# A graph network's second node stage, taken into the edge loop that scatters rows

## The chip, the cores and the metric

The kernel runs on one core of one Trainium2 chip. The metric is device time in microseconds (us) of one execution. TensorE (PE) multiplies matrices, VectorE (DVE) and ScalarE (ACT) work elementwise, GpSimd (POOL) issues the indirect DMAs, SyncE (SP) issues most of the plain ones.

## The reference

Two graph layers over N = 12500 nodes of 128 features and 212500 edges sorted by `dst`, each behind a layer norm and a relu, with a residual:

```
h = relu(layernorm(x));  x = x + L0(h)      # GAT-like, segment sum by dst
h = relu(layernorm(x))
e = concat(h[src], h[dst], edge_attr)       # 3 x 128 features of each edge
m = relu(e @ W_weight + b_weight) * sigmoid(e @ W_gate + b_gate)
x = x + segment_sum(m, src)                 # L1: summed by src
```

## The kernel before

Edges are taken in 208 groups of 1024 (8 rows `j` of 128). Everything is float32 but for one-hot matrices and for values split into three bfloat16 parts. The program is one order of instructions for each engine, written out by hand; semaphores tie the engines together, and each engine works in its own order only.

1. *First node stage*: 25 tiles of 512 nodes give the table of layer 0.
2. *By-dst loop*: rows gathered by POOL with indirect DMAs; layer 0's sums by `dst` are added to `x1` in HBM. The same loop finds `pos`, the place of each edge in the order by `src`.
3. *Second node stage* (`nodes(1)` on each engine): all of `x1` is read again in 25 tiles, normalised, turned on PE, multiplied by the first 256 rows of both weights, and stored as `table_a` (the part by `src`, 256 columns) and `table_b` (the part by `dst` with the bias, 256 columns). On DVE a counting step (L1520 to L1538) that the last loop needs stands ahead of it.
4. *Scatter loop* (L596, L855, L1073, L1583): for each group, PE turns the 1024 edge rows (`turn_edges`), multiplies them by `w_edge`, and adds the rows of `table_b` by one-hot products. The table rows of a group lie in a window of 128 nodes, loaded by SP into one of four slots `nodes_w`; ACT and DVE split them into three bfloat16 parts (`first_part`, `first_rest`, `second_part`, `third_part`). ACT moves the result to one of four `rows` slots (`evict_rows`), and POOL writes its 8 x 128 rows to `parts` in HBM, in `src` order, with 8 indirect DMAs (L606). A `rows` slot is free again when its DMAs have landed (`placed`).
5. *By-src loop*: `parts` read back in order, `table_a` rows added by windows, the gate applied, sums by `src` added to HBM.
6. *Last*: four partial sums are added up.

What sets the order around the change: POOL may issue group q's DMAs when ACT has moved its rows (`part_up`) and DVE has its indices (`sidx_up`); ACT and DVE may fill slot q when the DMAs of group q-4 have landed; PE may write a PSUM bank of group q+1 when ACT has emptied it of group q.

Of the kernel before, what the change touches and what calls it, by code (L numbers as in the profile page):

```python
# [5 lines left out]
P = 128  # L6
F = 128
HEADS, HD = 4, 32
J = 8
GE = J * P  # L10
# [25 lines left out]
def gnn_kernel(nc, x, src, dst, edge_attr, W, a, W_weight, b_weight, W_gate, b_gate, out):  # L36
# [16 lines left out]
    GC = G + U  # L53
    TAIL = (G + 1) * GE - E
    KH = 2 * G + 4
    ZERO = -(-N // GU // 2) * 2
# [4 lines left out]
    with ExitStack() as ctx:  # L61
# [9 lines left out]
        def dram(name, shape, dt=F32):  # L71
# [9 lines left out]
        table_b = dram("table_b", [N + P, 2 * F])  # L81
# [109 lines left out]
        ab = rows[:].rearrange("p s j f -> p s (j f)")[:, :, 0:2 * C * 2 * F].rearrange(  # L191
            "p s (h c f) -> p s h c f", h=2, c=C)
# [35 lines left out]
        consts, weights, w_ps, w_sb = sem("consts"), sem("weights"), sem("w_ps"), sem("w_sb")  # L228
        edges_in = sem("edges_in")
        prep_dve, prep_diag, prep_ps = sem("prep_dve"), sem("prep_diag"), sem("prep_ps")  # L230
        real_up, turned, idx_up = sem("real_up"), sem("turned"), sem("idx_up")
        hist_hot, hist_ps, hist_up, total_ps = sem("hist_hot"), sem("hist_ps"), sem("hist_up"), sem("total_ps")
        first_up, first_ps = sem("first_up"), sem("first_ps")
        counted_up, counted_ps = sem("counted_up"), sem("counted_ps")
# [6 lines left out]
        node_tp, node_ht, node_ps, half_up = sem("node_tp"), sem("node_ht"), sem("node_ps"), sem("half_up")  # L241
        node_out, scores_dve, scores_up = sem("node_out"), sem("scores_dve"), sem("scores_up")

        a_first, a_second, b_first, b_second = sem("a_first"), sem("a_second"), sem("b_first"), sem("b_second")
# [24 lines left out]
        part_act, part_dve = sem("part_act"), sem("part_dve")  # L269
        placed = sems("placed", U)  # L270
# [45 lines left out]
        def slot_rounds(s, layer):  # L316
            return layer * (T // XU + (1 if s == 0 else 0))
# [4 lines left out]
        def _(sp):  # L322
# [17 lines left out]
            def load_nodes(layer, t, i, s):  # L340
                sp.wait_ge(node_xd, layer * T + t + 1)
                sp.wait_ge(node_xn, layer * T + t + 1)
                sp.dma_start(xt[0:used(t), s].rearrange("p c f -> p (c f)"),
                             node_rows(x1 if layer else x, t)).then_inc(x_in[s], 16)

            def nodes(layer):
                with sp.Fori(0, T // XU) as i:
                    for s in range(XU):
                        load_nodes(layer, XU * i + s, i, s)
                load_nodes(layer, T - 1, T // XU, 0)  # L350
                sp.wait_ge(nodes_done, layer + 1)
# [52 lines left out]
            for s in range(U):  # L404
                load_edges(s, s, GE)
# [1271 lines left out]
```

## Time and profile before

| | us |
|---|---|
| median of three runs | 5400.2 (5396.41 to 5405.28) |
| the profiled execution, its own time | 5401.1 |
| its span, first to last instruction | 5399.5 |
| second node stage, end of the by-dst loop to the first scatter | 134.4 |
| scatter loop, first scatter to 4483.0, where the by-src loop begins | 2126.1 |

Over the whole span PE is busy 71%, POOL 67%, DVE 61%, ACT 38%; these are averages over stages of different make, so the profile is read stage by stage: which engine runs without a gap there, and what the others wait for. A row's time is from the span's start; in a view by stretch, counts stand in brackets and PEclk is the granted clock as a share of the full one. A record in the timeline merges neighbours of one line; float32 products on PE leave two records each.

### The profile page before, as it was taken

Reading aid. Unit: us, or ns where it says so; the run is one execution under the profiler, and the core shown is the slowest. Engines: PE = TensorE matmul, PEld = TensorE weight load, DVE = VectorE, ACT = ScalarE, POOL = GpSimd, SP = SyncE. Lnnn points to the kernel's source line nnn. Section 1 sums busy time; section 2 is a strip of 40 time slices with the busy share of each in tenths; the row PEclk is TensorE's granted clock in tenths of the full one; section 3 lists DMA queues with packets and bytes.
Section 4 is the critical chain, followed back from the end, with each engine's and each line's share of the span. In section 5 each row is a group of like instructions: output and inputs, shape, how many; then the busy total and the mean of one; then the engine's idle time right before and its main releaser. Section 6 shows DMA issues by size and latency. Waiting matters only on the chain.

```text
span 5399.5 us, 118475 instructions
## 1 busy us (share of the span) xinstructions
PE 3818.9 (71%) x32741; PEld 3024.3 (56%) x33107; DVE 3301.6 (61%) x7367; ACT 2040.9 (38%) x4548; POOL 3636.7 (67%) x3908
## 2 busy tenths in 40 slices
PE   6666666555565655797777888777778876888882
PEld 4455555555555555465556666655566654666662
DVE  7998777777777777752222222222222226999996
ACT  4122222222222222453333333333333335788882
POOL 5777777777777777357777777777777774444441
PEclk9888888888888888899999999999999998999996
DMA  5333333333333333565555555555555558999998
GB/s 162 99 81 81 75 78 76 76 78 76 76 78 76 75 78 76 165 219 171 169 167 167 166 166 171 167 167 167 169 167 167 167 161 267 321 322 320 322 325 309
DMA packets 458000, 866.31 MB, mean 160 GB/s; under 512 B 122766, under 2 KB 276056, under 8 KB 457700
## 3 DMA queue, kind: packets, MB, share of 16 engines
q1 hardware_dynamic: 215031, 439.00, 26.3%
q0 software_dynamic: 177312, 379.95, 24.6%
q10 hardware_dynamic: 65620, 46.95, 2.7%
q8 instruction: 12, 0.20, 0.0%
q14 instruction: 25, 0.20, 0.0%
HBM read 558.92 MB, written 313.00 MB: 161 GB/s over the span
## 4 chain that ended last, share of the span: by engine, by line
POOL 43%; issue 20%; DMA 16%; DVE 8%; PE 7%; ACT 4%; POOLq 1%; SPq 1%; ACTq 1%; DVEq 0%
POOL parts L606 18%; POOL rows L588 13%; POOL gat L588 13%; DMA parts<-rows,sidx 8%; DMA rows<-parts 6%; ACT rows L1067 2%; DVE gat L1612 2%; PE ps L669 1%; PE ps L727 1%; DVE msg L1620 1%; PE ps L848 1%; PE ps L890 1%; PE ps L851 1%; PE ps L903 1%; DVE msg L1460 1%
## 5 line engine op out<-in xcount | busy, mean ns | idle before, releaser
L606 POOL DMA_INDIRECT parts<-rows,sidx x1664 | 1617.1, 972 | 518.7 <-issue 458.7
L769 PE MATMUL ps<-msg,to_node 128*128 128x128 f32 x3328 | 612.7, 360 | 746.0 <-DVE msg L1460 746.0
L848 PE MATMUL ps<-w_edge,gat 128*128 128x256 f32 x3328 | 1056.5, 401 | 0.9 <-DVE hot L1552 0.9
L769 PEld LDWEIGHTS ps<-msg,to_node 128*128 128x128 f32 x3328 | 567.0, 265 | 767.8 <-issue 767.8
L588 POOL DMA_INDIRECT gat<-table,sidx x832 | 793.6, 954 | 260.5 <-issue 258.0
L588 POOL DMA_INDIRECT rows<-table,sidx x832 | 792.9, 953 | 253.6 <-issue 250.6
L1067 ACT ACTIVATE rows<-ps 128x512 f32<-128x512 f32 x832 | 454.0, 600 | 1330.7 <-DMA parts<-rows,sidx 1284.1
L1570 DVE COPY rows<-srcf 128x8 f32 (+1 forms) x208 | 40.4, 194 | 1432.8 <-DMA parts<-rows,sidx 1432.7
L851 PE MATMUL ps<-hot,to_edge 128*128 128x256 bf16 x4992 | 854.1, 282 | 0.0
L1039 ACT ACTIVATE earlier<-ps,less_three 128x512 bf16<-128x512 f32 x416 | 263.4, 684 | 1202.1 <-PE ps L778 1179.2
L851 PEld LDWEIGHTS ps<-hot,to_edge 128*128 128x128 bf16 x4992 | 506.9, 102 | 290.9 <-issue 33.5
L848 PEld LDWEIGHTS ps<-w_edge,gat 128*128 128x128 f32 x3328 | 542.8, 202 | 74.2 <-ACT rows L1067 45.9
L714 PE MATMUL ps<-tail,ident_b 128*128 128x512 bf16 x472 | 197.5, 437 | 494.4 <-DVE hot L1552 278.9
L1360 DVE TENSOR_SCALAR to_edge<-ps,iota_p 128x1024 bf16<-128x1024 f32 x417 | 534.1, 1281 | 1.7 <-PE ps L714 1.7
L1612 DVE TENSOR_TENSOR gat<-ps,rows 128x1024 f32<-128x1024 f32 x416 | 489.6, 1218 | 9.8 <-PE ps L890 8.2
L890 PE MATMUL ps<-nodes_w,to_edge 64*128 64x256 f32 x3328 | 424.3, 395 | 2.6 <-ACT to_edge L1097 1.8
L1032 ACT ACTIVATE hot_t<-ps 128x512 bf16<-128x512 bf16 x416 | 225.8, 594 | 429.5 <-issue 288.1
L890 PEld LDWEIGHTS ps<-nodes_w,to_edge 64*128 64x128 f32 x3328 | 308.6, 189 | 69.3 <-issue 29.3
L714 PEld LDWEIGHTS ps<-tail,ident_b 128*128 (+1 forms) x836 | 51.6, 99 | 474.1 <-issue 377.7
L903 PE MATMUL ps<-msg,to_node 128*64 128x128 f32 x3328 | 229.4, 280 | 94.3 <-ACT xn L1109 91.2
L633 POOL DMA_DIRECT2D x<-xn x104 | 85.7, 824 | 250.9 <-ACT xn L1109 155.0
L1620 DVE SCALAR_TENSOR_TENSOR msg<-gat,ea 128x1024 f32<-128x1024 f32 x208 | 253.2, 1218 | 0.0
(233 smaller groups left out, 6909.7 us busy)
## 6 DMA issues: line engine op xcount, KB each, us to landing
rows<-parts SPq DMA_DIRECT2D x208, 1028.0 KB, 7.5
ea<-in_edge_attr SPq DMA_DIRECT2D x422, 256.0 KB
nodes_w<-table_b SPq DMA_DIRECT2D x208, 128.0 KB
parts<-rows,sidx POOLq DMA_INDIRECT x1664
nodes_w<-table_a SPq DMA_DIRECT2D x416, 64.0 KB, 5.1
gat<-table,sidx POOLq DMA_INDIRECT x832
rows<-table,sidx POOLq DMA_INDIRECT x832
x1w<-x ACTq DMA_DIRECT2D x208, 64.0 KB
```

Of the source, the lines that this page charges most:

```text
L588: nc.gpsimd.indirect_dma_start(out=fetched(s)[:, j * TW:(j + 1) * TW], out_offset=None, in_=table0, in_offset=bass.IndirectOffsetOnAxis(ap ...
L606: nc.gpsimd.indirect_dma_start(out=parts, out_offset=bass.IndirectOffsetOnAxis(ap=sidx[:, s, j:j + 1], axis=0), in_=rows[:, s, j, :], in_o ...
L769: mmi = pe.matmul(out_ps, to_node[:, s % 2, j * P:(j + 1) * P], msg[:, s % 2, j * F:(j + 1) * F], start=(j == 0), stop=(j == J - 1))
L848: pe.matmul(z, eat[:, s % 2, j // 4, (j % 4) * P:(j % 4 + 1) * P], w_edge[:], start=True, stop=False)
L851: mmi = pe.matmul(z, to_edge_h[s % 2][:, j * P:(j + 1) * P], b_parts[:, s, part, :], start=False, stop=(part == 2))
L890: mmi = pe.matmul(ps[:, 4 + u // 2 * 2 + a, (u % 2) * 2 * F:(u % 2 + 1) * 2 * F], to_edge[a * H:(a + 1) * H, s % 2, u * P:(u + 1) * P], no ...
L903: mmi = pe.matmul(ps[a * H:(a + 1) * H, 2 + a, 0:F], by_src[:, s, u, a, :], msg[:, s % 2, at:at + F], start=(u == 0), stop=(u == J // 2 - 1))
L1039: nc.scalar.activation(earlier[:, 4 * h:4 * h + 4, :].rearrange("p j e -> p (j e)"), ps[:, 3 + 3 * h, :], ACT.Relu, bias=less_three[:]).th ...
L1067: nc.scalar.activation(rows[:, s, 2 * k:2 * k + 2, 0:2 * F], ps[:, 4 + k, :].rearrange("p (j f) -> p j f", j=2), ACT.Copy).then_inc(part_u ...
L1360: return nc.vector.tensor_scalar(to, spread.rearrange("p b n -> p (b n)"), iota_p[:], None, ALU.is_equal)
L1612: nc.vector.tensor_tensor(pre[:, s % 2, 4 * h:4 * h + 4, :].rearrange("p (a j) f -> p a j f", a=2), ps[:, 4 + 2 * h:6 + 2 * h, :].rearrang ...
L1620: nc.vector.scalar_tensor_tensor(msg[:, s % 2, :].rearrange("p (j f) -> p j f", j=J), pre[:, s % 2, :, 0:F], 0.0, sig[:, s % 2], ALU.max, ...
```

## The change

There is no second node stage and no `table_b`. In the scatter loop SP loads each group's window of 128 rows from `x1` itself; the engines normalise it, turn it, multiply it by `w_nodes` (256 columns) and add the bias, three groups ahead of its use. In every second group they do the same to a block of 121 nodes for `table_a` (104 blocks over 208 groups), and SP stores that block. The first three windows are made ahead of the loop. The edge rows are turned in two halves through one PSUM bank (bank 2), so that bank 3 is free for the nodes. On DVE the counting step moves behind the scatter loop, and the copy that waits for a free `rows` slot moves from the middle of a group's step to its end. `turn_sources` and `source_products` do on PE for a block what `turn_window` and `window_products` do for a window; `window_out` and `source_out` are ACT's relu of what was turned, `window_root` and `source_root` the square roots of the variances. The diff, cut to the loop and what stands ahead of it on DVE:

```diff
@@ SP
+            def load_window(n, g, s):
...
+                sp.wait_ge(part_dve, 2 * n + 1)
...
+                sp.dma_start(nodes_w[:, s, 0:F], x1[bass.ds(first, P), :]).then_inc(bw_in[s], 16)
...
+            def load_step(s, q, turn, i, edges, g=None):
+                at = U * i + s if g is None else g
+                if there(g, 5):
+                    load_window(q + 5, at + 5, (s + 1) % U)
+                if s % 2 == 1:
+                    store_sources(turn, i, s // 2)
+                    if there(g, U):
+                        load_sources(turn + 1, i + 1, s // 2)
+                sp.wait_ge(z1_up, 4 * (q + U + 1))
+                sp.sem_inc(past_waits, 1)
+                load_edges(at + U if there(g, U) else s, s, edges)
@@ PE
-            nodes(1)
+            def turn_window(s, n, sources):
...
+                pe.wait_ge(win_norm, n + 1)
+                pe.wait_ge(win_up, n + 1)
+                pe.wait_ge(src_up, sources + 1)
+                pe.transpose(ps[:, 3, 0:F], nodes_w[:, s, F:2 * F], ident[:]).then_inc(node_tp, 1)
...
+            def window_products(n):
+                pe.wait_ge(node_ht, T + n + 1)
+                pe.matmul(ps[:, 3, F:3 * F], ht[:, 0, 0:P], w_nodes[:, 2 * F:4 * F], start=True,
+                          stop=True).then_inc(node_ps, 1)
...
+            def scatter_step(s, q, f, i, turn, g=None):
+                following = turn if s < U - 1 else turn + 1
+                if there(g, 1):
+                    turn_half((s + 1) % U, q + 1, following, 0)
                 pe.wait_ge(to_edge_up[1], f + 1)
                 spread_rel(1, i, s + 1)
+                if there(g, 3):
+                    turn_window((s + 3) % U, q + 3, 2 * turn + (s + 1) // 2)
                 pe.wait_ge(part_act, 2 * q + 2)
-                pe.wait_ge(part_dve, 2 * q + 2)
+                pe.wait_ge(part_dve, 2 * q + 10)
                 pe.wait_ge(ea_t, 2 * q + 4)
...
+                edge_products(s, q, 0)
+                if there(g, 3):
+                    window_products(q + 3)
+                edge_products(s, q, 1)
+                if there(g, 1):
+                    turn_half((s + 1) % U, q + 1, following, 1)
+                edge_products(s, q, 2)
+                if s % 2 == 0:
+                    turn_sources(2 * turn + s // 2, q + (3 if g is None else min(3, G - 1 - g)))
+                edge_products(s, q, 3)
+                if s % 2 == 0:
+                    source_products(2 * turn + s // 2)
@@ ACT
+            def scatter_step(s, q, turn, g=None):
+                if there(g, 1):
+                    evict_turned(s + 1, q + 1, 0)
+                if there(g, 2):
+                    first_part((s + 2) % U, q + 2)
+                if there(g, 3):
+                    window_out(q + 3)
+                if there(g, 2):
+                    second_part((s + 2) % U, q + 2)
+                act.wait_ge(placed[s], 16 * J * turn + 32)
+                evict_rows(s, q, 0)
+                evict_rows(s, q, 1)
+                if there(g, 1):
+                    evict_turned(s + 1, q + 1, 1)
+                evict_rows(s, q, 2)
+                if s % 2 == 0:
+                    source_out(2 * turn + s // 2)
+                evict_rows(s, q, 3)
+                if s % 2 == 0:
+                    source_rows(s // 2, 2 * turn + s // 2, turn)
+                elif there(g, 1):
+                    source_root((s + 1) // 2 % 2, 2 * turn + (s + 1) // 2)
+                if there(g, 5):
+                    window_root((s + 1) % U, q + 5)
@@ DVE
+            def window_scale(s, n):
+                dve.wait_ge(node_std, T + n + 1)
+                nc.vector.reciprocal(rstd[:, s, 0:1], std[:, s, 0:1]).then_inc(node_rstd, 1)
+                dve.wait_ge(node_rstd, T + n + 1)
+                nc.vector.tensor_scalar(nodes_w[:, s, F:2 * F], nodes_w[:, s, 0:F], mv[:, s, 0, 0:1], rstd[:, s, 0:1],
+                                        ALU.subtract, ALU.mult).then_inc(win_norm, 1)
...
+                if there(g, 2):
+                    third_part((s + 2) % U, q + 2)
+                if there(g, 3):
+                    window_bias((s + 3) % U, q + 3)
+                if there(g, U):
+                    window_scale(s, q + U)
+                if s % 2 == 0:
+                    source_scale(s // 2, 2 * turn + s // 2)
+                elif there(g, 1):
+                    source_stats((s + 1) // 2 % 2, 2 * turn + (s + 1) // 2, turn if s < U - 1 else turn + 1)
+                if there(g, 5):
+                    window_stats((s + 1) % U, q + 5, turn + (1 if s < U - 1 else 2))
+                dve.wait_ge(placed[s], 16 * J * turn + 32)
...
+            with dve.Fori(0, passes) as w:
+                windows(1, w, w + 1)
+                relative(1, dst_of(0), 0, 0)
+                dve.wait_ge(spread_up[1], w * G + w + 1)
+                by_node(to_edge_h[0]).then_inc(to_edge_up[1], 1)
+                for g in range(U):
+                    window_stats(g, w * G + g, w * GU)
+                source_stats(0, 2 * w * GU, w * GU)
+                for g in range(U):
+                    window_scale(g, w * G + g)
+                window_bias(0, w * G)
+                first_rest(0, w * G)
+                window_bias(1, w * G + 1)
+                third_part(0, w * G)
+                first_rest(1, w * G + 1)
+                window_bias(2, w * G + 2)
+                third_part(1, w * G + 1)
+                window_stats(0, w * G + U, w * GU + 1)
```

PE in the scatter loop before, from the spreading of a group's places to its second bank (`gat` is the turned edge rows, `hot` the three parts of the window, `to_edge` the one-hot matrix):

```order
L714 ISA [waits to_edge_up1]
L714 MATMUL ps<-tail,ident_b 128x512 x2
L841 ISA
L843 REGISTER_ALU [waits part_dve,part_act]
L845 ISA [waits ea_t]
L848 MATMUL ps<-w_edge,gat 128x256 [waits part_up]
L851 MATMUL ps<-hot,to_edge 128x256 x3
L848 MATMUL ps<-w_edge,gat 128x256
L851 MATMUL ps<-hot,to_edge 128x256 x3
L845 REGISTER_ALU
L848 MATMUL ps<-w_edge,gat 128x256 [waits part_up]
L851 MATMUL ps<-hot,to_edge 128x256 x3
```

The same place of PE now, up to the second bank (`nodes_w` holds the normalised window, `ht` its turned relu):

```order
L832 ISA [waits win_up,win_norm]
L833 MATMUL ps<-ident,nodes_w 128x128 [waits src_up]
L869 ISA
L870 REGISTER_ALU [waits part_act]
L871 REGISTER_ALU [waits part_dve]
L852 ISA [waits ea_t]
L855 MATMUL ps<-w_edge,gat 128x256 [waits part_up]
L857 MATMUL ps<-hot,to_edge 128x256 x3
L855 MATMUL ps<-w_edge,gat 128x256
L857 MATMUL ps<-hot,to_edge 128x256 x3
L836 REGISTER_ALU
L837 MATMUL ps<-w_nodes,ht 128x256 [waits node_ht]
```

A transpose with three waits stands ahead of the first bank, and a product that waits for ACT's relu behind it. On PE now, the end of an even group's step and the start of the next one:

```order
L842 REGISTER_ALU
L843 REGISTER_ALU [waits src_norm]
L844 MATMUL ps<-ident,xn 128x121 [waits win_up]
L852 REGISTER_ALU
L855 MATMUL ps<-w_edge,gat 128x256 [waits part_up]
L857 MATMUL ps<-hot,to_edge 128x256 x3
L855 MATMUL ps<-w_edge,gat 128x256
L857 MATMUL ps<-hot,to_edge 128x256 x3
L848 MATMUL ps<-w_nodes,ht 121x256 [waits src_ht]
L823 ISA [waits ea_in2]
L825 MATMUL ps<-ident,ea 128x128 [waits ea_t]
```

Before, the last bank's products were followed at once by the next group's transposes; now `src_ht`, a relu that ACT does behind three of its evictions, is waited for between them. On DVE in the scatter loop before, the part of a group's step from the wait for a free slot on:

```order
L1570 REGISTER_ALU [waits placed0]
L1570 COPY rows<-srcf 128x8
L1572 REGISTER_ALU
L1573 TENSOR_TENSOR sidx<-shift,dump 128x8 [waits dve1]
L1575 ISA
L1545 ISA [waits part_dve]
L1546 ISA [waits bw_in2]
L1547 TENSOR_TENSOR hot_t<-nodes_w,hot 128x256 [waits part_act]
L1577 REGISTER_ALU
L1578 REGISTER_ALU [waits spread_up1]
L1360 TENSOR_SCALAR to_edge<-ps,iota_p 128x1024 [waits z1_up]
L1551 REGISTER_ALU
```

And on DVE now, from the third part to that wait:

```order
L1611 TENSOR_TENSOR hot<-hot_t,hot 128x256 [waits part_act]
L1586 TENSOR_TENSOR nodes_w<-ps,bias 128x256 [waits node_ps]
L1579 RECIPROCAL rstd<-std 128x1 [waits node_std]
L1581 TENSOR_SCALAR nodes_w<-nodes_w,mv,rstd 128x128 [waits node_rstd]
L1596 REGISTER_ALU
L1597 RECIPROCAL rstd<-std 121x1 [waits src_std]
L1598 REGISTER_ALU
L1600 TENSOR_SCALAR xn<-xt,mv,rstd 121x128 [waits src_tp,scores_dve]
L1572 BN_STATS stats<-nodes_w 128x6 [waits bw_in3]
L1573 REGISTER_ALU
L1575 BN_AGGR mv<-stats 128x2 [waits node_dve]
L1647 COPY rows<-srcf 128x8 [waits placed2]
```

The wait for the slot now stands behind all that is new in the step: seven instructions in this, an even group's, step.

## Rows read from the trace of the kernel before

**Rows 1.** Busy by stretch: length, PE, PEld, DVE, ACT, POOL, PEclk, DMA share, GB/s.
```profile
2222.50:2356.86 134.36, 112.05 (x344) 56.37 (x346) 104.42 (x445) 77.57 (x211) 26.67 (x51) 0.89 0.75 258
2356.86:4483.00 2126.14, 1630.82 (x10205) 1257.98 (x10359) 580.11 (x2071) 758.52 (x1656) 1617.12 (x1664) 0.94 0.54 167
4483.00:5399.50 916.50, 713.49 (x7488) 542.47 (x7488) 829.02 (x862) 652.27 (x1665) 349.20 (x420) 0.93 1.01 319
```

**Rows 2.** The page's costliest groups: line, operation, count, busy, idle before and releaser.
```profile
L606 POOL DMA_INDIRECT parts<-rows,sidx x1664 | 1617.1, 972 | 518.7 <-issue 458.7
```

**Rows 3.** POOL's timeline around the first scatter: start, length, what, idle before.
```profile
2344.29 0.52 POOL L562 DMA_DIRECT2D table_a<-rows  x1
2356.86 1.05 POOL L606 DMA_INDIRECT parts<-rows,sidx  x1 [12.05 <-issue]
2358.21 1.00 POOL L606 DMA_INDIRECT parts<-rows,sidx  x1 [0.30 <-issue]
```

**Rows 4.** ACT's timeline, first eviction of two neighbouring groups while slots are free.
```profile
2355.05 0.60 ACT L1067 ACTIVATE rows<-ps 128x512 f32<-128x512 f32 x1
2362.44 0.60 ACT L1067 ACTIVATE rows<-ps 128x512 f32<-128x512 f32 x1 [0.95 <-PE ps L851]
```

**Rows 5.** The timeline in the middle of the loop: ACT and PE.
```profile
3308.36 1.09 ACT L1067 ACTIVATE rows<-ps 128x512 f32<-128x512 f32 x2 [6.39 <-DMA parts<-rows,sidx]
3310.80 0.38 PE L714 MATMUL ps<-tail,ident_b 128*128 128x512 bf16 x1 [2.66 <-DVE hot L1552]
```

**Rows 6.** PE's timeline in the loop, at full clock.
```profile
2354.85 0.60 PE L848 MATMUL ps<-w_edge,gat 128*128 128x256 f32 x2
2355.28 0.49 PE L851 MATMUL ps<-hot,to_edge 128*128 128x256 bf16 x3
...
2359.42 1.04 PE L834 MATMUL ps<-ident,ea 128*128 128x128 f32 x8
2360.51 0.38 PE L714 MATMUL ps<-tail,ident_b 128*128 128x512 bf16 x1
```

**Rows 7.** Lines of the node stage: ns of one, min/median/max, and shapes.
```profile
L1255 DVE BATCH_NORM_STATS2 stats<-xt x200: 260/277/296, 15.8 to 2329.3; 128x6 f32<-128x128 f32 x100
L1260 DVE BATCH_NORM_AGGREGATE mv<-stats x200: 147/150/184, 16.8 to 2329.9; 128x2 f32<-128x6 f32 x100
L1267 DVE RECIPROCAL rstd<-std x50: 144/169/180, 18.9 to 2331.8; 128x4 f32<-128x4 f32 x50
L1272 DVE TENSOR_SCALAR xn<-xt,mv,rstd x100: 331/341/368, 19.5 to 2332.4; 128x128 f32<-128x128 f32 x100
L1280 DVE TENSOR_TENSOR rows<-ps,bias x50: 389/424/426, 2246.1 to 2342.3; 128x256 f32<-128x256 f32 x50
L961 ACT ACTIVATE std<-mv,eps x50: 282/297/298, 18.5 to 2330.1; 128x4 f32<-128x4 f32 x50
```

**Rows 8.** POOL's indirect DMAs alone (busy, count): beside the histogram; two stretches of L606.
```profile
115.00:178.00 63.00, 48.73 (x47) 1.00 0.50 165
...
2356.90:2438.50 81.60, 62.40 (x64) 1.00 0.62 186
2438.50:4440.00 2001.50, 1523.59 (x1569) 0.95 0.55 167
```

**Rows 9.** The timeline early in the scatter loop, DVE and POOL at one moment.
```profile
2383.71 0.42 DVE L1547 TENSOR_TENSOR hot_t<-nodes_w,hot 128x256 f32<-128x256 f32 x1 [2.25 <-ACT hot L1054]
2383.81 1.17 POOL L606 DMA_INDIRECT parts<-rows,sidx  x1 [0.30 <-issue]
```

**Rows 10.** DVE's timeline: the counting step's start, the first tile's statistics.
```profile
2223.00 0.74 DVE L1520 COPY ends_of<-total 32x8 f32<-32x8 f32 x4
...
2234.87 0.88 DVE L1255 BATCH_NORM_STATS2 stats<-xt 128x6 f32<-128x128 f32 x4 [1.08 <-DMA xt<-x]
```

**Rows 11.** Timeline at the loop's end: DVE's last instruction there, and SP's first load behind it.
```profile
4443.71 0.36 DVE L1343 TENSOR_SCALAR start_src<-start_src 128x420 f32<-128x420 f32 x1
...
4483.37 0.43 SPq L443 DMA_DIRECT2D rows<-parts  x1
```

More of the change, by code:

```diff
@@ L189, in gnn_kernel @@
         to_edge_b = to_edge[:, 0, :].bitcast(BF16)[:, 0:GE]
[L191 to L192 removed]
+        x_src = [xt[0:AB, k, 0, :] for k in range(2)]
+        n_src = xn[0:AB, 0, 0, :]
+        a_rows = msg[0:AB, 1, 0:2 * 2 * F].rearrange("p (k f) -> p k f", k=2)
         flat_gat = gat[:].rearrange("p s f -> p (s f)")
@@ L716, in spread_rel @@
                 mmi.then_inc(spread_up[phase], 1)
-            nodes(0)
+            node_turned(0, 0)
+            for s in range(XU):
+                node_turned(s + 1, (s + 1) % XU)
+                node_products(s, s)
+            turn_ids()
+            limits()
+            with pe.Fori(0, T // XU - 1) as i:
+                for s in range(XU):
+                    t = XU * (i + 1) + s
+                    node_turned(t + 1, (s + 1) % XU)
+                    node_products(t, s)
+            node_products(T - 1, 0)
             pe.wait_ge(node_out, T + 1)
@@ new lines, in node_step @@
+            def node_step(t, i, s, ahead=3):
+                turned_out(t + 1, s + 1)
+                if ahead >= 2:
+                    normalise(t + 2, (s + 2) % XU)
+                if ahead >= 3:
+                    root(t + 3, (s + 3) % XU)
+                outs(t, i, s)
+            for k in range(3):
+                root(k, k)
+                if k > 0:
+                    normalise(k - 1, k - 1)
+            turned_out(0, 0)
+            for s in range(XU):
+                node_step(s, 0, s)
@@ L1011, in nodes @@
+            ids_out()
+            with act.Fori(0, T // XU - 2) as i:
                 for s in range(XU):
-                    step(T - 1 - XU + s, T // XU - 1, s, ahead=min(3, XU - s))
-                outs(layer, T - 1, T // XU, 0)
-            nodes(0)
+                    node_step(XU * (i + 1) + s, i + 1, s)
+            for s in range(XU):
+                node_step(T - 1 - XU + s, T // XU - 1, s, ahead=min(3, XU - s))
+            outs(T - 1, T // XU, 0)
             act.wait_ge(x_copied, 16 * LAST)
@@ L1091, in _ @@
+                for k in range(2):
+                    turn = act.snap(w * GU + GU - 2 + k)
+                    for s in range(U):
+                        scatter_step(s, U * turn + s, turn, G - 2 * U + U * k + s)
             act.wait_ge(windows_known, 2)
```

618 lines of the change are left out of this document (284 added, 334 removed).

## Prediction

> **What bounds the kernel now.** I read the busy time by stretch first, then the costliest groups by line, then the timeline at both ends and in the middle of the scatter loop. By stretch [rows 1] two pieces matter: the node stage, 134.4 us from the end of the by-dst loop to the first scatter, with PE, DVE and ACT taking turns, and the scatter loop, 2126.1 us. In the loop POOL shows 1617 us busy of 2126 and PE 1631, so by shares PE would be the bound. The groups say otherwise: the 1664 indirect DMAs take 972 ns each, and the idle time ahead of them is nearly all "issue", time that waits for nothing [rows 2]; the second one starts 0.30 us behind the first's end [rows 3], and 1664 x (0.972 + 0.30) = 2117 us is the loop. POOL issues without a break, 10.2 us a group.
>
> How fast the other engines could go is seen in the first groups, while slots are free: ACT's first evictions of neighbouring groups start 7.39 us apart [rows 4]. In the middle of the loop the same line waits 6.39 us for DMAs of the group that held the slot four groups before, and PE sits idle 2.66 us [rows 5]. POOL needs that slot's new rows only three groups later, some 29 us. So PE, ACT and DVE have 10.2 - 7.4 = 2.8 us to spare in each group, and lateness of one group does not reach POOL; only a mean pace above 10.2 us would.
>
> **What is removed, and what stands in its place.** The 134.4 us are not all saved. The first window cannot be read before it lands. On SP its load stands where the first tile's load stood, behind the same eight loads of edge rows, and that tile's statistics began at 2234.87 after a wait for the DMA [rows 10]. The counting step, from 2223.00 to 1.08 us before that, 10.8 us, is moved away [rows 10], but it only covered this wait (its place is taken by the loop's own start on DVE), so I take 2234.9 as the start of the new chain. From there, with durations of the node stage [rows 7] and PE's in the loop [rows 6]:
> - statistics of four windows and one block: 5 x (0.277 + 0.150) and some 0.1 of hand-over each, 2.6 us;
> - scaling four windows: 4 x (0.169 + 0.341 + 0.06) = 2.3 us, the first window's turn beside it;
> - three windows, each a round of bias 0.42, first part (the bias's shape) 0.42, relu 0.30 (the small ACT row), product 0.43, and four hand-overs of 0.1: 2.0 us, three times 6.0 us. The product of 256 float32 columns is the distance from a `w_edge` product to the next line, 2355.28 - 2354.85 = 0.43 us, and a transpose 1.09 / 8 = 0.14 us [rows 6];
> - group 0 on PE: half the edge rows 0.55, spreading 0.4, a window 0.14, the first bank 1.5, a window's product 0.43: 3.0 us;
> - DVE's end of the step, which now has the indices last: bias 0.42, two scalings 1.1, statistics 0.43, copy and indices 0.4: 2.4 us;
> - POOL's start behind its release: first eviction's end 2355.65 to 2356.86, 1.2 us [rows 3, 4].
>
> Sum 17.5: the first scatter at 2252.4 instead of 2356.86, **104.5 us earlier**. Bounds: were PE at half clock (PEclk is 0.89 in that stretch [rows 1]), its 4.9 us there are twice as long, 2257; were half of the rounds hidden in each other, 2248. So 100 to 109 us.
>
> **What the loop gets.** PE: a transpose and a product for each group and half as many for the blocks, 1.5 x 0.57 = 0.86 us, 7.39 + 0.86 = 8.25. New waits stand in PE's order: the window's product for ACT's relu, the block's for a relu behind three evictions, the next window for the block's copy. Behind each stand that group's products, for which ACT's evictions wait, and POOL only far behind. Their cost is not in the trace: nothing, where the relu is done beside a bank's 1.5 us of products, up to an eviction of 0.60 and a relu of 0.30 for each, 1.8 us for the two groups that share a block. I take 0.5 us a group, between these ends: 8.75. With the clock of the loop, 0.94 [rows 1], some 9.3. DVE: bias 0.42, scaling 0.51, statistics 0.43 and half the latter two again, 1.8 us on 580 / 208 = 2.8; ACT: 1.5 roots and relus of 0.30 and half a copy of 0.42, 1.1 us on 758 / 208 = 3.6 [rows 1, 7]. All stay under 10.2 us, so I cost this work at nothing: POOL's issue hides it. Without that cover each 0.1 us a group costs 21 us. SP gets two block DMAs in every second group, an issue of about 0.43 us each [rows 11], ahead of edge rows that are needed three groups later. The bytes rise by some 30 KB a group (windows of half the width, a block in and out) on 1.7 MB (167 GB/s x 10.2 us), with the DMA engines at 0.54 [rows 1].
>
> The counting step goes behind the loop on DVE. There DVE had its last instruction at 4443.71, and the by-src loop began at 4483.37 [rows 11]: 10.8 us fit into 39.7. Uncovered they would cost 10.8.
>
> **What could touch POOL itself.** The length of POOL's instruction is not quite free of DVE. Beside the histogram, where DVE runs two-input instructions back to back, it is 48.73 / 47 = 1.037 us; in the first groups of the scatter loop 62.40 / 64 = 0.975, in the rest 1523.59 / 1569 = 0.971 [rows 8]. One DMA that began 0.10 us after DVE's subtraction of two SBUF tensors took 1.17, 0.20 longer [rows 9]. The Trainium skill, page "SBUF — State Buffer", section "Who interferes with whom", has GpSimd and VectorE share a port pair: an instruction with two SBUF inputs holds off GpSimd's reads, and a `tensor_scalar` from SBUF to SBUF in its two-port mode blocks GpSimd outright; it infers that `tensor_tensor` leaves descriptor generation alone. Rows 8 and 9 agree with the sharing and not with that inference, since the instruction that lengthened the DMA was a `tensor_tensor`.
>
> The loop keeps its two subtractions of 0.42 us a group and gets 1.5 scalings of 0.34. Lower end: nothing, as in the loop now. Upper end: two new meetings of 0.20 in every group, 0.4 x 208 = 83 us, possible because DVE's steps follow the DMAs' landings and so meet POOL in the same phase each time. I take the first groups' excess, 0.004 us a DMA, since there the phases drift: 1664 x 0.004 = 7 us.
>
> **Sum**, against the profiled execution's 5401.1: - 104.5 + 0 + 7 = 5303.6. The median of the runs shown is 0.9 lower: **5303 us**, 1.8% faster.
>
> **Rivals.**
> 1. *POOL's DMAs grow longer.* For it: rows 8 and 9, and more DVE work in a fixed phase. Against: the two subtractions in each group cost nothing in the loop now. One meeting of 0.20 a group gives 42 us, 5338; two give 83, 5379. By the page's rule a `tensor_scalar` blocks for its whole length; with 0.34 of [rows 7] for each of 1.5, that is 0.51 a group, 106 us, 5402. Chance 0.14, of which 0.02 for the last.
> 2. *The compute pace becomes the bound, and the kernel is slower.* The place is PE's order: with one PSUM bank for nodes, each window's transpose waits for the copy of the block before it, and that for PE's own product behind ACT's evictions. It decides from 10.2 + 104.5 / 208 = 10.7 us a group. If every new hand-over is exposed (three a group of about 0.9) the pace is 8.25 + 2.7 = 11.0, + 0.8 x 208 = 166 us: 5462. For it: PE has no other work to take up while it waits. Against: 1.5 us of products stand between each cause and its wait, and a slower PE is also an idle one less, with slots 29 us ahead. Chance 0.05; a pace of 10.3 to 10.6, 5320 to 5385, another 0.04.
> 3. *The change doesn't bring the scatter forward as it says*: SP's window loads or the chain of three windows take twice as long, 17.5 us more, 5320; or table blocks hold up the loop's end. For it: many engines in turn, none measured in this order. Against: PE, DVE and ACT are otherwise empty there. Chance 0.05.
>
> **Chances and range.** My forecast has 0.72, with its own range 5288 to 5325 (first scatter 2248 to 2257, POOL's term 0 to 15). The measurement tells 0.2%, 11 us, from no change. Slower by more than that is rival 2's slow part, 0.05; within it, the edge of rivals 1 and 2, 0.03; faster 0.92. The range goes up through one and two meetings a group of rival 1: 5285 to 5380.
>
> **What would show it.** Right: the first indirect DMA of the scatter near 2252, its mean still near 0.971 with 0.30 between, 10.2 us a group; ACT's line still waiting for the slot's DMAs, less than the 6.39 us of now, PE's idle under 2.66; the last scatter 104 us earlier and the rest shifted. Wrong: POOL waiting for ACT's rows or DVE's indices at group starts (rival 2), L606 above 0.98 us (rival 1), a first scatter behind 2265 (rival 3).

## The result and the profile after

The kernel after takes 5306.2 us (median of 4 runs, 5304.1 to 5310.0), the kernel before 5402.7 beside it: a ratio of 0.9824, 95% interval 0.9807 to 0.9841. The forecast was 5303, in a range from 5285 to 5380.

The stretches of the profiled execution, which took 5309.96 us (columns as in [rows 1]):

```profile
2222.50:2252.61 30.11, 15.62 (x63) 10.01 (x64) 17.40 (x62) 8.63 (x22) 0.00 (x0) 0.60 0.38 87
2252.61:4389.50 2136.89, 1875.05 (x11279) 1438.55 (x11277) 962.51 (x3509) 950.49 (x2372) 1627.77 (x1664) 0.92 0.56 169
4389.50:5308.10 918.60, 712.25 (x7488) 543.55 (x7488) 831.44 (x862) 652.66 (x1665) 348.73 (x420) 0.94 1.01 318
```

The stage of 134.36 us has become one of 30.11; the scatter loop is 10.8 us longer than in [rows 1], the rest 2.1. In the loop PE's busy time rose by 244 us, DVE's by 382, ACT's by 192, and of these 818 us only 10.7 show in POOL's busy time and 10.8 in the length of the loop. From the execution's 5401.1 to 5309.96: first scatter 104.2 us earlier, from the first scatter to the last 10.4 more (2133.2 against 2122.8), behind it 2.7 more.

POOL at the first scatter, and its group (the answer to [rows 2, 3]; the idle time holds the 40.8 us ahead of the first one):

```profile
2252.61 1.01 POOL L616 DMA_INDIRECT parts<-rows,sidx  x1 [40.81 <-DVE sidx L1650]
2253.93 0.99 POOL L616 DMA_INDIRECT parts<-rows,sidx  x1 [0.30 <-issue]
```
```profile
L616 POOL DMA_INDIRECT parts<-rows,sidx x1664 | 1627.8, 978 | 547.2 <-issue 451.3
```

POOL's issue still sets the loop: 0.30 us between two of them, whoever is named ahead of them. But the mean of one is 978 ns, not 972.

ACT's first evictions while slots are free (the answer to [rows 4]), three groups:

```profile
2248.82 0.60 ACT L1102 ACTIVATE rows<-ps 128x512 f32<-128x512 f32 x1 [0.35 <-PE ps L857]
2257.42 0.60 ACT L1102 ACTIVATE rows<-ps 128x512 f32<-128x512 f32 x1 [0.27 <-PE ps L857]
2265.42 0.58 ACT L1102 ACTIVATE rows<-ps 128x512 f32<-128x512 f32 x1
```

Two groups, one with a block and one without, take 16.6 us, 8.3 each (7.39 before). In the middle of the loop (the answer to [rows 5]) ACT still waits for the slot's DMAs, and PE's idle time is now at the block's product:

```profile
3300.06 1.09 ACT L1102 ACTIVATE rows<-ps 128x512 f32<-128x512 f32 x2 [4.06 <-DMA parts<-rows,sidx]
...
3312.34 1.13 PE L848 MATMUL ps<-w_nodes,ht 128*121 128x256 f32 x2 [1.97 <-ACT ht L1085]
```

What lengthens POOL's instruction is seen where two of them stand beside DVE (timeline, start and length):

```profile
2831.15 0.42 DVE L1606 TENSOR_TENSOR hot_t<-nodes_w,hot 128x256 f32<-128x256 f32 x1 [2.03 <-ACT hot L1094]
2831.19 1.22 POOL L616 DMA_INDIRECT parts<-rows,sidx  x1 [0.30 <-issue]
2831.49 1.28 DVE L1409 TENSOR_SCALAR to_edge<-ps,iota_p 128x1024 bf16<-128x1024 f32 x1
...
2832.68 0.42 DVE L1611 TENSOR_TENSOR hot<-hot_t,hot 128x256 bf16<-128x256 f32 x1
2832.72 1.22 POOL L616 DMA_INDIRECT parts<-rows,sidx  x1 [0.30 <-issue]
```

Each subtraction starts 0.04 us ahead of POOL's instruction and ends 0.38 behind its start; POOL's takes 0.25 longer. Call that a meeting, and what POOL's instruction takes above 0.97 us its excess. Over the whole trace the excess is the subtraction's end less POOL's start less 0.13 us, where it began 0.03 to 0.29 us ahead (but for one case at 0.036 that shows none); nothing, where it began later. And one meeting brings the next: with the comparison between them (L1409), the two subtractions start 1.53 us apart, and a lengthened POOL instruction of 1.22 with its 0.30 of issue brings POOL's next start 1.53 behind too. In all 25 groups of this trace in which the first subtraction cost POOL over 0.03 us, the second one began 0.03 to 0.1 us ahead of POOL's next instruction. Where the two subtractions start, counted back from POOL's next instruction (all groups of a trace; the last column is the one that holds POOL):

```
                           over 0.9 us  0.9 to 0.3  under 0.03  0.3 to 0.03
before   first, second       5, 5       198, 197      0, 0        2, 4
after    first, second      48, 19      128, 138      3, 0       26, 48
```

Before, they came at nearly the same point of POOL's period in every group, and it was a harmless one: DVE went from the slot's landing to the first subtraction, which waited for ACT's first part in 10 of 208 groups. Now it waits for that part in 206, and ACT ends it at any point of POOL's period:

```profile
L1606 DVE TENSOR_TENSOR hot_t<-nodes_w,hot 128x256 f32<-128x256 f32 x208 | 88.7, 426 | 643.2 <-ACT hot L1094 640.4
```

The theory to test (A): the 10.4 us are these meetings. The rival (B): any added work or transfer lengthens POOL's instructions. Beside it: is the loop's compute hidden with the margin that the prediction gave, and where does the chain ahead of the first scatter start?

### The profile page after: what moved, and what is told of

It is laid out like the page before. It is cut to its first block, busy times and chain, and to the rows that moved or that the text cites. A ratio compares the mean times of both kernels' runs of the same rounds, so it can differ in the third digit from the quotient of the medians.

```text
span 5308.1 us, 125356 instructions
## 1 busy us (share of the span) xinstructions
PE 3995.3 (75%) x33743; PEld 3157.7 (59%) x33743; DVE 3600.1 (68%) x8423; ACT 2164.3 (41%) x5076; POOL 3618.5 (68%) x3857
## 4 chain that ended last, share of the span: by engine, by line
POOL 44%; issue 20%; DMA 17%; DVE 7%; PE 7%; ACT 3%; POOLq 1%; ACTq 1%; SPq 0%; DVEq 0%
POOL parts L616 18%; POOL gat L601 13%; POOL rows L601 13%; DMA parts<-rows,sidx 8%; DMA rows<-parts 6%; ACT rows L1102 2%; DVE gat L1714 2%; PE ps L855 1%; PE ps L723 1%; PE ps L857 1%; PE ps L924 1%; DVE msg L1722 1%; PE ps L937 1%; DMA out_x<-rows 1%; DVE msg L1509 1%
## 5 line engine op out<-in xcount | busy, mean ns | idle before, releaser
L1102 ACT ACTIVATE rows<-ps 128x512 f32<-128x512 f32 x832 | 481.5, 607 | 1033.1 <-DMA parts<-rows,sidx 920.2
L857 PE MATMUL ps<-hot,to_edge 128*128 128x256 bf16 x4992 | 842.0, 279 | 0.0
L1409 DVE TENSOR_SCALAR to_edge<-ps,iota_p 128x1024 bf16<-128x1024 f32 x417 | 534.1, 1281 | 7.2 <-PE ps L699 7.2
L1606 DVE TENSOR_TENSOR hot_t<-nodes_w,hot 128x256 f32<-128x256 f32 x208 | 88.7, 426 | 643.2 <-ACT hot L1094 640.4
L699 PE MATMUL ps<-tail,ident_b 128*128 128x512 bf16 x836 | 314.9, 466 | 13.7 <-DVEq L1402 13.7
L825 PE MATMUL ps<-ident,ea 128*128 128x128 f32 x1664 | 273.2, 291 | 10.6 <-ACT gat L1069 10.6
L937 PEld LDWEIGHTS ps<-msg,to_node 128*64 128x64 f32 x3328 | 181.7, 137 | 129.7 <-ACT to_node L1186 102.7
L1502 DVE TENSOR_REDUCE dst_score<-ps 128x32 f32<-128x96 f32 x208 | 53.3, 256 | 300.2 <-DMA rows<-table,sidx 155.2
```

The source lines that it names most:

```text
L699: mmi = pe.matmul(spread[:, h, :], pick_row, rel_rows[:, s % 2, h * GE // 2:(h + 1) * GE // 2], start=True, stop=True)
L825: mmi = pe.transpose(ps[:, 2, (j % 4) * P:(j % 4 + 1) * P], ea[:, s, j * F:(j + 1) * F], ident[:])
L857: mmi = pe.matmul(z, to_edge_h[s % 2][:, j * P:(j + 1) * P], b_parts[:, s, part, :], start=False, stop=(part == 2))
L937: mmi = pe.matmul(ps[a * H:(a + 1) * H, 2 + a, 0:F], by_src[:, s, u, a, :], msg[:, s % 2, at:at + F], start=(u == 0), stop=(u == J // 2 - 1))
L1102: nc.scalar.activation(rows[:, s, 2 * k:2 * k + 2, 0:2 * F], ps[:, 4 + k, :].rearrange("p (j f) -> p j f", j=2), ACT.Copy).then_inc(part_u ...
L1409: return nc.vector.tensor_scalar(to, spread.rearrange("p b n -> p (b n)"), iota_p[:], None, ALU.is_equal)
```

## Experiments

From here on "excess" is the sum over POOL's 1664 instructions of what each takes above 0.970 us: 3.0 us before, 13.7 after. Times without an interval are single runs.

**e1.** The wait for the slot back in the middle of DVE's step:

```diff
                 nc.vector.tensor_tensor(shift[:], shift[:], inside[:], ALU.mult).then_inc(dve1, 1)
+                dve.wait_ge(placed[s], 16 * J * turn + 32)
+                (copy of srcf into rows, then sidx)
                 if there(g, 2):
                     dve.wait_ge(part_dve, 2 * q + 12)
                     first_rest((s + 2) % U, q + 2)
...
-                dve.wait_ge(placed[s], 16 * J * turn + 32)
-                (copy of srcf into rows, then sidx)
```

> Undoes one part of the change: on DVE the wait for a free rows slot, the copy and the indices stand again in the middle of the group's step, ahead of the two subtractions of split windows. Theory A (the loop is 10.4 us longer than before because the subtractions of two SBUF tensors, no longer tied to the landing of POOL's DMAs, meet the first 0.1 us of a POOL instruction at drifting phases): with the wait in the middle they follow the landing again, so few meetings; POOL's mean falls from 0.978 to 0.971 to 0.973 us, first to last scatter from 2133.2 to 2123 to 2126 us, time 5296 to 5300. Rival B (any added DVE or DMA work lengthens POOL's instructions, wherever the wait stands): mean stays at 0.978, 5306. Rival C (behind the wait DVE's new work comes too late for PE): POOL waits for ACT's rows, loop above 2140 us, time above 5313.

```profile
L616 POOL DMA_INDIRECT parts<-rows,sidx x1664 | 1637.1, 984 | 546.2 <-issue 461.0
```

5309.6 us (0.9829, 0.9812 to 0.9845), first to last scatter 2142.7, excess 23.0: by the trace worse, not better (the time, 3.5 us above the kernel after, is not separate from it). The part of A on the cause of the phases fell: the landing itself now comes at any phase. DVE's copy behind that wait starts within 0.1 us of a POOL start in 42 of 207 groups, before in 172. The second subtraction stands in the last column of the table above 108 times of 205. That the meetings are the cost is not touched by it.

**e2.** The subtractions short (the second and third parts of a window are then new in 16 of 256 columns only):

```diff
-                nc.vector.tensor_tensor(b_rest[:, s % 2, :], nodes_w[:, s, :], b_parts[:, s, 0, :],
+                nc.vector.tensor_tensor(b_rest[:, s % 2, 0:16], nodes_w[:, s, 0:16], b_parts[:, s, 0, 0:16],
...
-                nc.vector.tensor_tensor(b_parts[:, s, 2, :], b_rest[:, s % 2, :], b_parts[:, s, 1, :],
+                nc.vector.tensor_tensor(b_parts[:, s, 2, 0:16], b_rest[:, s % 2, 0:16], b_parts[:, s, 1, 0:16],
```

> The kernel after, with the two subtractions of the split windows done on 16 of 256 columns only (the rest of the second and third part is left stale, so the product with the window is not the full one); order and waits stay. Theory A (these two instructions lengthen POOL's by blocking them while they run): an instruction of some 0.17 us in place of 0.42 can hold POOL for at most 0.04 us beyond the 0.13 that POOL needs anyway, so the mean falls to 0.971, first to last scatter to 2123 us, time 5296. Rival B (scaling, bias or statistics on DVE, or the added DMA bytes, lengthen POOL's): mean stays at 0.977 to 0.978, time 5306.

```profile
L616 POOL DMA_INDIRECT parts<-rows,sidx x1664 | 1617.2, 972 | 548.7 <-issue 446.3
```

5294.9 us (0.9802, 0.9785 to 0.9818), 2122.8 from the first to the last scatter, excess 3.1: the loop is as long as before, with all the rest of the added work in it. A, not B. But of these 3.1 us, 2.1 come from the scalings that the change added (L1581 and L1600). In this run they began 0.15 to 0.20 us ahead of POOL's instruction 46 times, and each time it took 0.02 to 0.06 us longer; in the kernel after none stood there:

```profile
2873.68 0.35 DVE L1581 TENSOR_SCALAR nodes_w<-nodes_w,mv,rstd 128x128 f32<-128x128 f32 x1
...
2873.84 1.03 POOL L616 DMA_INDIRECT parts<-rows,sidx  x1 [0.30 <-issue]
```

**e3.** Each subtraction twice, the first time into a spare place:

```diff
+                nc.vector.tensor_tensor(spare[:, 0, :], nodes_w[:, s, :], b_parts[:, s, 0, :], ALU.subtract)
                 nc.vector.tensor_tensor(b_rest[:, s % 2, :], nodes_w[:, s, :], b_parts[:, s, 0, :],
...
+                nc.vector.tensor_tensor(spare[:, 1, :], b_rest[:, s % 2, :], b_parts[:, s, 1, :], ALU.subtract)
                 nc.vector.tensor_tensor(b_parts[:, s, 2, :], b_rest[:, s % 2, :], b_parts[:, s, 1, :],
```

> The kernel after, with each of the two subtractions of a group done twice (the first time into a spare place): 416 more DVE instructions of 0.42 us with both inputs in SBUF. Theory A: meetings about double, the excess over 0.970 us goes from 13.7 us in total to 25 to 40 us (up to 0.67 us for one if POOL gets no turn between the two), time 5317 to 5333. Rival B (it is not these instructions): mean 0.978 and 5306, as DVE has time left over.

```profile
L617 POOL DMA_INDIRECT parts<-rows,sidx x1664 | 1651.2, 992 | 547.7 <-issue 447.3
```

5327.9 us, excess 37.2, 2157 from first to last scatter: A again, at the upper end.

**e4.** As e3, but with one input: `tensor_scalar(spare[:, 0, :], nodes_w[:, s, :], 1.0, None, ALU.mult)` ahead of the first, the same on `b_rest` ahead of the second.

> The kernel after, with a multiplication by 1.0 of the same 256 columns (one SBUF input, tensor_scalar, SBUF output into a spare place) ahead of each of the two subtractions. Theory A (only instructions with two SBUF inputs hold POOL off): those new ones add nothing, the excess stays at 10 to 16 us in total, time 5304 to 5310 (the phase of the old ones may shift). Rival, the page's rule that a tensor_scalar from SBUF to SBUF in its two-port mode blocks GpSimd: 416 more meetings at random phases, each about as likely and as long as a subtraction's, excess 25 us or more, time 5317 or more, and single POOL instructions lengthened where only the tensor_scalar runs.

5306.1 us, excess 13.7. By the time, nothing; by the rows, the rival has a point:

```profile
2301.20 0.28 DVE L1613 TENSOR_SCALAR hot_t<-hot_t 128x256 f32<-128x256 f32 x1
2301.24 1.08 POOL L617 DMA_INDIRECT parts<-rows,sidx  x1 [0.30 <-issue]
2301.40 0.41 DVE L1614 TENSOR_TENSOR hot<-hot_t,hot 128x256 bf16<-128x256 f32 x1
```

The one-input instruction held POOL's for 0.11 us, again what was left of it beyond 0.13 us, and this in 48 groups; it also kept the subtraction behind it out of POOL's start, and the two effects cancelled. So A's "only two SBUF inputs" is too narrow: this fast `tensor_scalar` (256 columns in 0.28 us) holds POOL as well. The kernel's own scalings by columns of a tile (L1581 and L1600, 128 columns in 0.35) did so in e2; in the trace after, 28 of them began 0.03 to 0.29 us ahead of POOL without it, none at the 0.15 to 0.20 us of e2. The bias addition with an input from PSUM (L1586) added at most 0.01 us in 77 such places. The Trainium skill, "SBUF — State Buffer", "Who interferes with whom", says that a `tensor_scalar` blocks GpSimd where it runs in a two-port mode; the rows of e4 and of e2 agree that a `tensor_scalar` can hold POOL, but in which mode either ran no run here shows.

**e5.** The counting step ahead of the windows' starts again. (The edit moved only its first 12 instructions, which take 6.1 us there, not all 10.8.)

> Undoes one part of the change: on DVE the counting step (10.8 us) stands again ahead of the windows' starts instead of behind the scatter loop. Theory (it only covered a wait, and costs nothing behind the loop): DVE's steps ahead of the loop end 10.8 us later, at 2239.9 instead of 2229.1, SP's first window load goes out at about 2237.4 instead of 2228.8 and lands some 3.5 us behind; first window statistics at 2240 to 2241 instead of 2234.5, first scatter at 2258 to 2259 instead of 2252.6, time 6 us more, 5312. Rival A (the step is late behind the loop and holds up the by-src loop): the end of the loop gains what the start loses, time within 3 us of 5306. Rival B (its whole length counts): first scatter 2263.4, 5317.

SP's first window load and the statistics, and POOL's first scatter (two views):

```profile
2233.75 4.10 SPq L416 DMA_DIRECT2D nodes_w<-x  x4
...
2235.52 0.29 DVE L1584 BATCH_NORM_STATS2 stats<-nodes_w 128x6 f32<-128x128 f32 x1 [0.26 <-DMA nodes_w<-x]
```
```profile
2256.12 1.01 POOL L616 DMA_INDIRECT parts<-rows,sidx  x1 [45.17 <-DVE sidx L1662]
```

5307.1 us, first scatter 3.5 us later, not 6: the load goes out 4.9 us later, but lands sooner, behind edge rows that have passed. So the cover was real but not whole. Behind the loop the step costs nothing: in the kernel after it runs on DVE from 4348.6 to 4359.6, and the by-src loop's first load goes out at 4389.6. From the last scatter to the end e5 takes 917.7 us; the runs with the step behind the loop take 915.4 (e1) to 924.1 (the kernel after), so rival A's gain at the end is not to be seen.

**e6 and e7.** More PE work: the product with `w_edge` twice for 4 and for 8 of a group's rows:

```diff
-                    pe.matmul(z, eat[...], w_edge[:], start=True, stop=False)
+                    for _ in range(2 if j < 4 else 1):
+                        pe.matmul(z, eat[...], w_edge[:], start=True, stop=_ == 0 and j < 4)
```

> The kernel after, with the edge rows' product with w_edge done twice for 4 of the 8 rows of each group (the second overwrites the first): 4 x 0.43 = 1.7 us more PE work a group. Theory (the loop's compute, 8.3 us a group, is hidden by POOL's 10.2): 8.3 + 1.7 = 10.0, still under 10.2, first to last scatter stays at 2133, within 10 us, POOL waits for nobody. Rival (PE's half clock and exposed hand-overs already bring the pace in the middle of the loop near 10.2): the loop grows by most of the 1.7, 250 us or more, time above 5500.

> As the run before, with all 8 rows' products twice: 3.4 us more PE work a group. Theory: 8.3 + 3.4 = 11.7 us a group, over POOL's 10.2, so the loop is PE's: 208 x 11.7 = 2434 us between first and last scatter, 300 us more, time 5608, and POOL waits at group starts for ACT's rows. Rival (PE has more room than its busy time says, or the pace is set elsewhere): less than 100 us more.

The scatter loop of e6 and of e7 (columns as above), and POOL in the middle of e7:

```profile
2253.06:4384.70 2131.64, 2074.53 (x12736) 1674.63 (x12940) 978.98 (x3509) 964.47 (x2373) 1625.00 (x1664) 0.99 0.56 169
```
```profile
2252.54:4691.50 2438.96, 2423.01 (x14400) 1990.70 (x14605) 968.00 (x3509) 982.88 (x2372) 1647.75 (x1664) 1.00 0.49 148
```
```profile
3310.92 0.97 POOL L616 DMA_INDIRECT parts<-rows,sidx  x1 [2.40 <-DVE sidx L1652]
...
3322.32 0.97 POOL L616 DMA_INDIRECT parts<-rows,sidx  x1 [1.50 <-ACT rows L1104]
```

e6 took 5305.7 us: 1.7 us of PE work a group for nothing, PE at 97% of the loop. A part of that came from the clock: the granted clock was 0.92 in the loop of the kernel after, 0.99 in e6 and 1.00 in e7, and PE's busy time rose by 200 us in e6, 0.96 a group. e7 took 5611.7, the loop 2438 us from first to last scatter (11.7 a group, as worked out), with POOL waiting where a group begins. Both runs agree with a pace of 8.3 and with 10.2 as the point from which it decides.

**e8.** Windows loaded as soon as their starts are known, and the subtractions in four pieces:

```diff
-            for s in range(U):
-                load_edges(s, s, GE)
+            load_edges(0, 0, GE)
...
-                sp.wait_ge(pass_go[1], w + 1)
+                sp.wait_ge(pass_dve[1], 7 * w + 3)
...
+            pool.wait_ge(bw_in[U - 1], 16)
+            (six pool.dma_start of edge rows, groups 1 to 3)
...
+                for c in range(0, 2 * F, 64):
+                    ins = nc.vector.tensor_tensor(b_rest[:, s % 2, c:c + 64], nodes_w[:, s, c:c + 64], b_parts[:, s, 0, c:c + 64],
```

> The kernel after, with two edits that the runs before point to. First, SP loads the first windows as soon as their starts are known, behind the edge rows of group 0 only; those of groups 1 to 3 are loaded by POOL, idle there, once the windows have landed. Second, each of the two subtractions of split windows is done in four pieces of 64 columns. Theory: the first window's statistics start when DVE is through with its steps ahead, 2229.2 instead of 2234.5, first scatter 5.3 us earlier, 2247 to 2248; a piece of some 0.2 us can hold POOL for at most 0.04 us, so POOL's mean is 0.972 to 0.973, first to last scatter 2123 to 2126; together 12 to 15 us less, 5291 to 5294. Rival A (POOL's loads come too late, or the transfers collide all the same): first scatter at 2252 or later. Rival B (four pieces back to back hold POOL as one long one): mean stays at 0.977 or more.

```profile
2592.09 0.62 DVE L1625 TENSOR_TENSOR hot<-hot_t,hot 128x64 bf16<-128x64 f32 x4
2592.24 1.32 POOL L626 DMA_INDIRECT parts<-rows,sidx  x1 [0.30 <-issue]
```

5304.0 us (0.9815, 0.9801 to 0.9828), excess 18.9, 2138 from first to last scatter. Rival B was right: the pieces start 0.13 us apart and take 0.22, so they hold POOL as one instruction of 0.62, longer than the whole one. The first scatter stood at 2245.7, but the by-dst loop had ended 5 us earlier in this run; counted from the last comparison of that loop it came 28.6 us later, against 30.5 in the kernel after.

**e9.** The kernel before, with DVE shifted against POOL by two instructions whose result nobody reads:

```diff
                 dve.wait_ge(part_act, 2 * q + 1)
+                for c in range(2):
+                    nc.vector.bn_stats(stats[:, 0, c, :], srcf[:].rearrange("p g j -> p (g j)")[:, 0:288])
                 nc.vector.tensor_tensor(b_rest[:, s % 2, :], nodes_w[:, s, :], b_parts[:, s, 0, :],
```

> The kernel before (with the second node stage), with two bn_stats over 288 columns put ahead of the first subtraction of each group on DVE, some 0.72 us, their result unused; bn_stats beside POOL's start lengthened nothing in the runs before. In the trace of before, that subtraction starts 0.8 to 0.9 us ahead of a POOL instruction in 140 of 205 groups, and the second one 0.5 to 0.6 ahead in 133: both are over when POOL starts. Theory A (the kernel before escaped the meetings by its phase alone): shifted by 0.72 the first one starts 0.1 to 0.2 us ahead of POOL and meets it in most groups, 0.1 to 0.2 us each: excess over 0.970 us from 3.0 to between 15 and 35 us in total, loop that much longer, time 5414 to 5436. Rival B (the excess comes from the windows' work or transfers of the kernel after): excess stays at 3 to 5 us, time 5400 to 5406, since POOL hides DVE's 0.72.

DVE, POOL (timelines) and POOL's group in e9:

```profile
3310.37 0.41 DVE L1549 TENSOR_TENSOR hot_t<-nodes_w,hot 128x256 f32<-128x256 f32 x1
...
3311.89 0.41 DVE L1554 TENSOR_TENSOR hot<-hot_t,hot 128x256 bf16<-128x256 f32 x1
```
```profile
3310.47 1.15 POOL L606 DMA_INDIRECT parts<-rows,sidx  x1 [0.30 <-ACT rows L1067]
3311.93 1.23 POOL L606 DMA_INDIRECT parts<-rows,sidx  x1 [0.30 <-issue]
```
```profile
L606 POOL DMA_INDIRECT parts<-rows,sidx x1664 | 1672.5, 1005 | 519.8 <-issue 460.5 <-ACT rows L1067 59.1 <-DVE sidx L1575 0.3
```

5461.2 us, 1.0114 of before (1.0096 to 1.0132): 59 us, where 15 to 35 more in the loop were expected. The loop is 55.2 us longer and the excess 55.4 higher, so the meetings are all of the loop's change; the forecast had counted the first subtraction only, and a first meeting brings the second one along (124 and 130 groups in the last column). The two new instructions themselves lengthened none by more than 0.01 us in 65 places. DVE had time to spare all along: idle 6.95 us a group at the same place. The kernel before was spared this by its phase.

**e10 and e11.** The first edit of e8 alone; then, with it, the bias between the comparison and the second subtraction:

> The kernel after with the first of the two edits of e8 alone: windows loaded as soon as their starts are known, edge rows of groups 1 to 3 by POOL behind them; the subtractions whole. Counted from the last comparison of the by-dst loop (the start of DVE's last instruction on picked), the first scatter came 30.5 us later in the kernel after and 28.6 in e8. Theory: the statistics start 5.4 us earlier, but SP issues the four windows 1.2 us apart and PE waits about 1 us for the edge rows of group 1, so 27 to 28.5 here; the loop's length as in the kernel after, 2130 to 2136; time 5302 to 5305. Rival (the start of the windows is not on the path): 30 to 31.

e10: 5299.3 us; the first scatter comes 28.3 us behind the last comparison, the loop 2134.5: as expected, the time some 3 us under it.

```diff
-                if there(g, 2):
-                    third_part((s + 2) % U, q + 2)
                 if there(g, 3):
                     window_bias((s + 3) % U, q + 3)
+                if there(g, 2):
+                    third_part((s + 2) % U, q + 2)
```

> The kernel of e10 (windows loaded early), with one more edit: on DVE the bias of a window (one input from PSUM, which lengthened no POOL instruction in 102 meetings) stands between the one-hot comparison and the second subtraction, instead of behind both. Theory: after a first meeting, the comparison of 1.28 us, as long as POOL's period, brings the second subtraction to 0.04 us ahead of POOL's next instruction (29 cases with 7.2 of the 13.7 us of excess in the kernel after); 0.33 us later it starts behind POOL's start and holds nothing, so the excess falls to 5 to 9 us, POOL's mean to 0.973 to 0.975, first to last scatter to 2126 to 2129, time 5296 to 5300. Rival (meetings are a matter of chance at any place): excess 12 to 17 us, 2132 to 2136, time 5300 to 5304.

```profile
L626 POOL DMA_INDIRECT parts<-rows,sidx x1664 | 1624.1, 976 | 521.3 <-issue 451.5
```

5299.2 us (0.9809, 0.9796 to 0.9822), excess 10.0, loop 2129.7: between the two theories. Fewer are full meetings (8 second subtractions start within the last 0.1 us, 29 in the kernel after), but more are short ones (64 in the last column, 48 after). With e10's single run (5299.3) it is the fastest here that does all the work, and faster than before beyond doubt; from the kernel after its interval isn't separate, and the 7 us rest on the traces: 3.2 ahead of the first scatter (27.3 us behind the last comparison, not 30.5), 3.5 in the loop.

## Why the prediction was right

- **The bound.** POOL's issue, 0.972 + 0.30 us for each of 1664, not PE with its higher share. Right; e6 and e7 show it from both sides.
- **104.5 us at the first scatter.** Measured 104.2, but by parts that cancel. The statistics took 2.6 us as worked out. The three rounds took 2.6 each, not 2.0: PE ran at half of its clock, 0.50 granted from 2237.70 to 2246.49, after 0.54 in the stretch before where it had little to do, and a window's product takes 1.22 there, 0.60 at full clock [rows 6].

```profile
2222.50:2237.70 15.20, 2.97 (x10) 1.69 (x10) 7.71 (x26) 2.67 (x7) 0.00 (x0) 0.54 0.73 163
2237.70:2246.49 8.79, 6.52 (x15) 3.45 (x16) 4.39 (x15) 2.64 (x8) 0.00 (x0) 0.50 0.06 15
```
```profile
2238.58 1.22 PE L837 MATMUL ps<-w_nodes,ht 128*128 128x256 f32 x2 [0.37 <-ACT ht L1077]
```

  Against that, most of the 2.3 us for scaling four windows lay beside the first round, which the sum had added. The upper bound (2257, half clock) charged the clock without this overlap.
- **The loop's compute at nothing.** Right: 8.3 us a group while slots are free, against 8.25 to 8.75; ACT's wait down to some 4 to 5 us, PE's idle at 2 us. The new wait on PE that costs most is the block's product behind a relu, as the prediction named it, and it reaches nobody.
- **7 us for POOL's lengthening.** The mechanism right, the size 10.4, inside 0 to 15. It was taken from the first groups' mean as a matter of drifting phases; the runs show the instructions (e2), the rule of each meeting, and that phase decides the size: with the same two subtractions in each group the excess is 3.0 us at one phase and 58.5 at another (e9), and 23.0 with the wait elsewhere (e1). That 7 came as near as it did is luck. The two meetings a group of rival 1 came in e9, on the kernel before, by the old subtractions and not by new work, in some 125 of 208 groups: 55 us. The prediction's "the two subtractions cost nothing in the loop now" was no evidence for the kernel after. Two of its signs of being right fell short for this reason: the mean is 0.978, not near 0.971, and the last scatter comes 93.8 us earlier (4385.85 against 4479.65), not 104.
- **Rival 1's second form** (`tensor_scalar` blocks for its whole length, 5402): the scalings of the change lengthened nothing in the kernel after, but they can: by 0.02 to 0.06 us in e2, and by 0.11 in the faster form of e4. None held POOL for its whole length.
- **Rivals 2 and 3** did not occur. Rival 2's sum holds at the one pace tried beyond 10.7, e7's 11.7. In rival 3 the chain took 18.1 us from the statistics, against 17.5.
- **The counting step.** It costs nothing behind the loop. That it covered only a wait ahead of it is right in part: 3.5 of 6.1 us showed (e5).

Open: why the phases changed. In the kernel after the first subtraction follows ACT's first part and no longer the landing; but where it follows the landing again (e1), the landing itself comes at changing phases. So the place of DVE's wait is not the cause alone; the smaller and more frequent loads were not tried alone.

## What to carry to other kernels

Where one engine's issue bounds a loop, work moved under it is free up to the pace, and the pace is read where the slots are still free; test it by adding work until it shows. What is not free is a meeting: read the duration of the bounding instruction itself beside each form that runs next to it, and not only who waits for whom, since such a stall stands in no wait. An order that costs nothing may do so by phase alone, and an unrelated edit of under a microsecond can take that away, as in e9.

## What the runs showed of the hardware

- An indirect DMA's instruction on POOL (0.971 us) that starts 0.03 to 0.29 us after a DVE instruction of 0.42 us with two SBUF inputs ends later by what is left of that instruction beyond 0.13 us, 0.27 at most. One that starts later on DVE adds nothing. The border of 0.03 is not sharp: in e9 six that began 0.014 to 0.029 us ahead held POOL, in e3 and the kernel after five at 0.030 to 0.036 did not.
- A scaling by columns (L1581, L1600; 0.35 us) that began 0.15 to 0.20 us ahead made POOL's instruction 0.02 to 0.06 us longer, 46 times in e2. Where it began 0.15 us ahead or less, POOL's kept its length, and the scaling took up to 0.41.
- Pieces of 0.22 us that overlap on DVE hold POOL through all of them (0.35 us longer in the row of e8); two whole instructions of 0.42 in a row (e3) let POOL in after the first: in 106 meetings with the first of a pair POOL's instruction took at most 0.26 longer.
- The holding goes both ways: the scaling L1581, 0.35 us alone, takes up to 0.58 in the trace after when it starts late in POOL's instruction, and then ends 0.03 behind that one's end (2833.54, 0.43 us long; 3687.24, 0.58).
